# Mixing stage of a soft mixture of experts: 12 slots recomputed and 20 read back, read maxima a tile ahead, last normalisation per four tiles

## The chip, the cores and the metric

One core of a Trainium2 chip. The metric is device time in microseconds of one execution; lower is better. The engines are TensorE (PE, its weight loads PEld), VectorE (DVE), ScalarE (ACT), GpSimd (POOL) and SyncE (SP), which here issues the DMAs. Each works through its own instructions in order, and waits on semaphores for the others.

## The reference

A decoder block over 64 sequences of 128 tokens of 128 features: self attention, cross attention and a soft mixture of experts, each added to its input and followed by a layer norm. The mixture, with 64 experts of 32 slots:

```python
logits = (einsum('tzd,ed->tze', x, phi_w) + phi_b).reshape(t, z, n, p)   # n=64 experts, p=32 slots
D = softmax(logits, axis=3)          # over the slots of an expert
C = softmax(logits, axis=2)          # over the experts of a slot
X_tilde = clip(einsum('tznp,tzd->npd', D, x), -33000., 65000.)
X_tilde = tanh(layernorm(X_tilde))
Y_tilde = einsum('npd,ndH->npH', X_tilde, expert_w) + expert_b[:, None, :]
Y = einsum('tznp,npH->tzH', C, Y_tilde)
out = layernorm(x + Y)
```

## The kernel before

The 8192 tokens are 64 tiles of 128. After attention and cross attention (to about 460 us) the mixture has three stages. **Gathering** (`gather_slots`, to 900 us) computes all logits of a tile in two units, each of 1024 columns (32 experts of 32 slots): logits on TensorE (L1009), maxima on VectorE, their subtraction by a matmul (L1016), exponential on ScalarE (L1046), sum, inverse, product on POOL (L1098), and the weighted sum of tokens. Beside it ScalarE copies 16 of each expert's 32 logits out of the bank (`keep_bank`, L1035, twice a unit, 16 experts of 16 slots each), and SP stores them to HBM (`w.kept`). The first `MADE` = 16 slots are not kept; mixing recomputes their logits.

**Experts** (`run_experts`, to 927 us) normalises and multiplies the 2048 slots; it also does mixing's first steps for tiles 0 and 1.

**Mixing** (`Mix`, `mix_slots`) takes a tile in two halves ("units", u = 2t and 2t + 1) of 16 slots by 64 experts. The first half is recomputed: six matmuls into two banks (`logits`, L1301), maxima over the experts (`peaks`, L1328); the first bank's maxima are subtracted by a matmul (`shift`, L1307), the second bank's by VectorE (L1337); ScalarE takes one exponential of 1024 columns (L1316). The second half is read from HBM (`load`, L1293, 512 KB a tile, two tiles ahead, three buffers): VectorE takes its maxima (L1332), POOL subtracts (`lower`, L1350), ScalarE takes the exponential (L1320). For each half VectorE sums and inverts (`invert_sums`, L1342, L1345), POOL multiplies (`divide`, L1357), TensorE transposes (L1432), ScalarE copies out (L1441), and TensorE multiplies with the experts' outputs (L1425). VectorE adds the residual and takes mean and variance (L1465 to L1471); POOL adds epsilon, raises to -1/2 and makes the shift (L1488, L1491, L1493); ScalarE normalises (L1450, Identity with scale and shift), and SP stores two tiles at a time (L1405).

The order of each engine is written out by hand: all run over steps k, two a tile, and `units(k, lag)` and `tiles(k, lag)` say which unit or tile an operation serves in step k. In the steady state, with t the tile whose exponentials are taken:

- VectorE: sum and inverse of t-1's second half; maxima of t, read maxima of t, subtraction of t; residual and statistics of t-3; sum and inverse of t's first half.
- ScalarE: copy of t-1's first half; both exponentials of t; copy of t-1's second half; Identity of an older tile.
- POOL: both divisions of t-1; subtraction of read logits of t; epsilon, power and shift of an older tile.
- TensorE: logits of t; product of t-2's first half; transposes of t-1's first half; shift of t; product of t-2's second half; transposes of t-1's second half.

An exponential overwrites a buffer that the division two units before has read; transposes have one PSUM tile, and wait for the copy of the unit before.

Of the kernel before, what the change touches and what calls it, by code (L numbers as in the profile page):

```python
# [18 lines left out]
ALU = mybir.AluOpType  # L19
# [15 lines left out]
MADE = SLOTS // 2  # L35
# [1068 lines left out]
def run_experts(nc, w, psX, mix):  # L1104
# [5 lines left out]
    with ExitStack() as ctx:  # L1110
# [23 lines left out]
        def _(dve):  # L1134
# [26 lines left out]
            mix.peaks(dve, 0)  # L1161
            dve.wait_ge(w.be_loaded, 16)
# [10 lines left out]
            mix.peaks(dve, 1)  # L1173

# [90 lines left out]
class Mix:  # L1265
# [7 lines left out]
    def __init__(self, nc, ctx, w, psX):  # L1273
        st = Store(nc, ctx, "mix")
        self.w = w
        self.read = [st.sb(f"read{i}", [128, 2, 16, 32]) for i in range(self.READS)]
        self.high = [st.sb(f"high{i}", [128, 16]) for i in range(2)]
        self.less = [st.sb(f"less{i}", [128, 2, 16, 32]) for i in range(2)]
        self.mx = [st.sb(f"mx{i}", [128, 16], F32R) for i in range(2)]
# [11 lines left out]
    def load(self, sync, t):  # L1291
        reach(sync, self.less_ready, t - self.READS + 1)
# [18 lines left out]
    def exponentials(self, act, t, half):  # L1311
        reach(act, self.c_ready, 2 * t - 1 + half)
        if half == 0:
            act.wait_ge(self.shifted, t + 1)
            act.wait_ge(self.lowered, t + 1)
            act.activation(self.e[0][:].rearrange("t p n -> t (p n)"),  # L1316
                           self.psL[t % 2].rearrange("t i x -> t (i x)"), ACT.Exp).then_inc(self.e_ready, 1)
        else:
            act.wait_ge(self.less_ready, t + 1)
            act.activation(self.e[1][:].rearrange("t p (i n) -> t i p n", i=2), self.less[t % 2][:], ACT.Exp)\  # L1320
                .then_inc(self.e_ready, 1)

    def peaks(self, dve, t):
# [4 lines left out]
        dve.tensor_reduce(mx[:].rearrange("t (i p) -> t i p", i=2),  # L1328
                          self.psL[t % 2].rearrange("t i (p n) -> t i p n", p=8), X, ALU.max).then_inc(self.mx_ready, 1)
        dve.wait_ge(self.loaded[t % self.READS], 16 * (t // self.READS + 1))  # L1330
        reach(dve, self.less_ready, t - 1)
# [3 lines left out]
        dve.wait_ge(self.mx_ready, t + 1)  # L1335
        second = self.psL[t % 2][:, 1, :].rearrange("t (p n) -> t p n", p=8)
        dve.tensor_tensor(second, second, mx[:, 8:16].bitcast(F32).unsqueeze(2).to_broadcast([128, 8, EXPERTS]),  # L1337
                          ALU.subtract).then_inc(self.lowered, 1)
# [8 lines left out]
    def lower(self, pool, t):  # L1347
        pool.wait_ge(self.high_ready, t + 1)
        reach(pool, self.e_ready, 2 * t - 2)
        pool.tensor_tensor(self.less[t % 2][:], self.read[t % self.READS][:],  # L1350
                           self.high[t % 2][:].unsqueeze(1).unsqueeze(3).to_broadcast([128, 2, 16, 32]),
                           ALU.subtract).then_inc(self.less_ready, 1)
# [9 lines left out]
def mix_slots(nc, w, mix, out):  # L1362
# [5 lines left out]
    with ExitStack() as ctx:  # L1368
        st = Store(nc, ctx, "last")
        cT = [st.sb(f"cT{i}", [128, 8, 128]) for i in range(2)]  # L1370
        y = [st.sb(f"y{i}", [128, 128]) for i in range(2)]
        stats = st.sb("stats", [128, 6])
        mv = [st.sb(f"mv{i}", [128, 2]) for i in range(2)]
        veps = st.sb("veps", [128, 1])
        rstd = [st.sb(f"rstd{i}", [128, 1]) for i in range(2)]
        shift = [st.sb(f"shift{i}", [128, 1]) for i in range(2)]
        res = [st.sb(f"res{i}", [128, 2, 128]) for i in range(2)]
# [17 lines left out]
        ORDER = range(UNITS + 9)  # L1395

        @block.sync
        def _(sync):
            for t in range(TILES + 4):
                if t + READS - 1 < TILES:  # L1400
                    mix.load(sync, t + READS - 1)
                if t >= 4 and t % 2 == 0:
                    p = (t - 4) // 2
# [200 lines left out]
```

## Time and profile before

| | us |
|---|---|
| median of 3 runs (lowest, highest) | 1380.32 (1377.62, 1383.22) |
| the profiled execution | 1381.27 |
| its span, first to last instruction | 1379.2 |

| busy, whole span | PE | PEld | DVE | ACT | POOL |
|---|---|---|---|---|---|
| us | 1286.2 | 1050.8 | 1105.5 | 896.5 | 1162.0 |
| share | 93% | 76% | 80% | 65% | 84% |

How to read it: busy times are sums over the instructions of an engine; matmuls are pipelined and their ends are modelled, so that a busy TensorE can hide short waits. A timeline line gives the start, the time from start to end, the engine and line, what is written from what, and in brackets the idle time before it with the engine that ended it. The next instruction of VectorE, ScalarE or POOL may start up to 0.1 us before the end of the one before.

### The profile page before, as it was taken

The numbers are of one execution on the slowest core, as the hardware profiler recorded it, in microseconds if no ns is written. First come the engines' busy times: TensorE is split into PE (matmuls) and PEld (weight loads), VectorE is DVE, ScalarE is ACT, GpSimd is POOL, SyncE is SP. The second block draws the span as 40 slices with busy tenths as digits, with TensorE's granted clock in tenths as the row PEclk, the third lists the DMA queues.
The fourth block names the chain that finished last, engine by engine and source line by source line (L and its number), as shares of the span: only waits on it lengthen the run. The fifth ranks groups of instructions, "written<-read, shape, count | busy, mean of one in ns | idle before, by whom it ended". The sixth has DMA issues, their size and how long they took to land. (4 is left out here: it accounts for less than half of the span.)

```text
span 1379.2 us, 31693 instructions
## 1 busy us (share of the span) xinstructions
PE 1286.2 (93%) x11006; PEld 1050.8 (76%) x11006; DVE 1105.5 (80%) x2462; ACT 896.5 (65%) x1670; POOL 1162.0 (84%) x1044
## 2 busy tenths in 40 slices
PE   6785899999998799999999999969999999999998
PEld 5664677777776577777777777659999999999997
DVE  4997466666666788888888888878999999999996
ACT  3996566666666477767777677645666666666664
POOL 3666587888886599999999999958999999999997
PEclk9997899999999999999999999999999999999999
DMA  4222434434341122222222222212222222232321
GB/s 111 79 83 76 131 112 121 123 111 132 112 122 52 54 92 84 85 89 95 85 84 92 92 85 85 85 60 83 88 86 83 91 79 95 74 100 70 103 70 32
DMA packets 90963, 123.74 MB, mean 90 GB/s; under 512 B 8803, under 2 KB 62628, under 8 KB 90804
## 3 DMA queue, kind: packets, MB, share of 16 engines
q1 hardware_dynamic: 90294, 121.49, 27.9%
q8 instruction: 90, 1.47, 0.5%
q14 instruction: 67, 0.55, 0.1%
q10 hardware_dynamic: 512, 0.23, 0.1%
HBM read 70.41 MB, written 51.33 MB: 88 GB/s over the span
## 5 line engine op out<-in xcount | busy, mean ns | idle before, releaser
L1098 POOL TENSOR_TENSOR gather_d<-gather_e,gather_rinv 128x1024 f32<-128x1024 f32 x128 | 245.2, 1915 | 35.9 <-DVE gather_rinv L1077 35.9
L1357 POOL TENSOR_TENSOR mix_c<-mix_e,mix_rinv 128x1024 f32<-128x1024 f32 x128 | 241.1, 1904 | 17.9 <-DVE mix_rinv L1345 16.0
L1425 PEld LDWEIGHTS last_Y<-kept_phi,last_cT 128*128 128x128 f32 x2048 | 248.3, 192 | 7.2
L1425 PE MATMUL last_Y<-kept_phi,last_cT 128*128 128x128 f32 x2048 | 249.1, 275 | 0.0
L1441 ACT COPY last_cT<-last_T 128x1024 f32<-128x1024 f32 x128 | 128.5, 1004 | 132.4 <-PE last_T L1432 132.4
L920 POOL TENSOR_TENSOR cross_kd<-first_pack,kept_consts 128x624 fp32r<-128x624 f32 x128 | 155.7, 1238 | 59.7 <-DMA first_pack<-first_halves 54.3
L819 DVE TENSOR_REDUCE cross_mx<-cross_S 128x8 fp32r<-128x624 f32 x128 | 103.6, 809 | 107.9 <-PE cross_S L637 107.9
L1342 DVE TENSOR_REDUCE mix_sums<-mix_e 128x16 f32<-128x1024 f32 x128 | 155.8, 1217 | 34.4 <-ACT mix_e L1316 34.0
L1073 DVE TENSOR_REDUCE gather_rsum<-gather_e 128x32 f32<-128x1024 f32 x128 | 156.1, 1220 | 25.8 <-ACT gather_e L1046 25.8
L1092 POOL TENSOR_TENSOR gather_dl<-gather_d,gather_dh 128x512 fp32r<-128x512 f32 x128 | 166.3, 1299 | 0.0
L1035 ACT COPY gather_keep<-gather_L 128x256 f32<-128x256 f32 x256 | 94.8, 370 | 95.7 <-PE gather_L L1009 95.3
L1432 PE MATMUL last_T<-kept_consts,mix_c 128*128 128x128 f32 x1024 | 134.6, 275 | 3.2 <-POOL mix_c L1357 1.1
L1046 ACT ACTIVATE gather_e<-gather_L 128x1024 f32<-128x1024 f32 x128 | 131.1, 1025 | 7.4
L741 ACT ACTIVATE cross_pT<-cross_P 77x1024 f32<-77x1024 f32 x128 | 131.3, 1029 | 0.6 <-PE cross_P L657 0.6
L1023 PE MATMUL slots_X<-gather_d,kept_xres 128*128 128x512 f32 x256 | 130.7, 592 | 0.0
L1350 POOL TENSOR_TENSOR mix_less<-mix_read,mix_high 128x1024 f32<-128x1024 f32 x64 | 122.6, 1916 | 7.4 <-DVE mix_high L1332 4.1
L1432 PEld LDWEIGHTS last_T<-kept_consts,mix_c 128*128 128x128 f32 x1024 | 114.8, 142 | 4.5 <-issue 2.5
L1067 DVE TENSOR_REDUCE gather_mx<-gather_L 128x16 fp32r<-128x512 f32 x128 | 88.6, 692 | 29.6 <-PE gather_L L1009 20.7
L1028 PE MATMUL slots_X<-gather_dh,gather_x2h 128*128 128x512 f32 x128 | 101.0, 789 | 2.9 <-DVE gather_x2l L1083 1.5
L1058 ACT CAST gather_dh<-gather_d 128x512 fp32r<-128x512 f32 x128 | 79.5, 621 | 31.4 <-PE slots_X L1030 19.6
L1069 DVE TENSOR_REDUCE gather_mx<-gather_L 128x16 fp32r<-128x512 f32 x128 | 87.2, 681 | 0.0
L1009 PE MATMUL gather_L<-over_w1h,kept_xh 128*128 128x512 f32 x256 | 81.5, 400 | 4.3 <-ACT gather_e L1046 3.3
(205 smaller groups left out, 2979.6 us busy)
## 6 DMA issues: line engine op xcount, KB each, us to landing
kept_logits<-gather_keep SPq DMA_DIRECT2D x128, 256.0 KB, 2.0
mix_read<-kept_logits SPq DMA_DIRECT2D x64, 512.0 KB, 3.8
first_halves<-first_qk SPq DMA_DIRECT2D x32, 412.0 KB, 3.2
first_pack<-first_halves SPq DMA_DIRECT2D x64, 128.0 KB
first_pack<-first_halves SPq DMA_DIRECT2D x32, 206.0 KB
first_pack<-first_halves SPq DMA_DIRECT2D x64, 78.0 KB
first_xTg<-in_xT SPq DMA_DIRECT2D x16, 256.0 KB, 2.8
kept_xres<-in_x SPq DMA_DIRECT2D x16, 256.0 KB, 3.2
```

The costliest lines, as they stand in the source:

```text
L741: act.activation(pT[n % 2][0:J, hs, :, :], psP[:, hs, :, :], ACT.Exp)\
L920: pool.tensor_tensor(kd[n % 2][:, q], keys[:, q].to_broadcast([128, 2, 4, JP]), w.own.unsqueeze(1).unsqueeze(3).to_broadcast([128, 2, 4, J ...
L1023: pe.matmul(psX[:, 2 * j + 1, :], w.xres[:, rows(u)], dd[u % 4][:, 1, :], start=first, stop=last)\
L1046: act.activation(e[u % 2][:], psL[u % 2][:].rearrange("p i (n s) -> p i n s", n=16), ACT.Exp)\
L1073: dve.tensor_reduce(rsum[u % 2][:].rearrange("p (i n) -> p i n", i=2), e[u % 2][:], X, ALU.add)\
L1092: pool.tensor_tensor(dl[u % 2][:], dd[u % 4][:, 0, :], dh[u % 2][:], ALU.subtract).then_inc(dl_ready, 1)
L1098: pool.tensor_tensor(dd[u % 4][:].rearrange("p i (n s) -> p i n s", n=16), e[u % 2][:], rinv[u % 2][:].rearrange("p (i n) -> p i n", i=2). ...
L1342: dve.tensor_reduce(self.sums[u % 2][:], self.e[u % 2][:], X, ALU.add).then_inc(self.sum_done, 1)
L1357: pool.tensor_tensor(self.cc[u % 2][:], self.e[u % 2][:], self.rinv[u % 2][:].unsqueeze(2).to_broadcast([128, 16, EXPERTS]), ALU.mult)\
L1425: ins = pe.matmul(psY[t % 2][:, 0:128], cT[u % 2][:, c, :], w.yk[:, 8 * (u % 2) + c, :], start=(u % 2 == 0 and c == 0), stop=(u % 2 == 1 a ...
L1432: ins = pe.transpose(psT[:, c, :], mix.cc[u % 2][:, 2 * c:2 * c + 2, :], w.ident)
L1441: act.copy(cT[u % 2][:], psT[:]).then_inc(cT_ready, 1)
```

## The change

`MADE` goes from 16 to 12: gathering keeps 20 slots of each expert (copies of 128x320, 320 KB a store), the matmuls of mixing's logits cover 768 columns (512 and 256), VectorE subtracts the maxima of 256, and a tile's load is 640 KB. The first half's exponential is two instructions: 12 slots from the banks and 4 of the read ones; POOL's subtraction is two as well (4 slots, 16 slots). The read maxima are a method of their own, `highest`, called for tile t+1 behind the subtraction of tile t; POOL subtracts two tiles ahead of the division it follows. Epsilon and power come for four tiles at once on POOL, the shift for four tiles on VectorE two steps later, the four Identities one a tile, eight tiles after, and a store is of four tiles. Buffers of y, mean, rstd and shift are three of four tiles.

```diff
-MADE = SLOTS // 2
+MADE = 12
...
             mix.peaks(dve, 0)
+            mix.highest(dve, 0)
...
     def logits(self, pe, t):
...
-            for i in range(2):
-                ins = pe.matmul(self.psL[t % 2][:, i, :], xs[:, at], ws[:, 512 * i:512 * i + 512],
-                                start=n == 0, stop=n == 2)
+            for i, c in enumerate((slice(0, 512), slice(512, MADE * EXPERTS))):
+                ins = pe.matmul(self.psL[t % 2][:, i, 0:c.stop - c.start], xs[:, at], ws[:, c], start=n == 0, stop=n == 2)
...
     def exponentials(self, act, t, half):
...
-            act.activation(self.e[0][:].rearrange("t p n -> t (p n)"),
-                           self.psL[t % 2].rearrange("t i x -> t (i x)"), ACT.Exp).then_inc(self.e_ready, 1)
+            act.activation(e[:, 0:MADE, :].rearrange("t p n -> t (p n)"), self.made(t), ACT.Exp)
+            act.wait_ge(self.less_ready, 2 * t + 1)
+            act.activation(e[:, MADE:16, :].rearrange("t p (i n) -> t i p n", i=2), less[:, :, 0:16 - MADE, :], ACT.Exp)\
+                .then_inc(self.e_ready, 1)
...
     def peaks(self, dve, t):
...
+        dve.wait_ge(self.mx_ready, t + 1)
+        second = self.made(t)[:, 512:MADE * EXPERTS].rearrange("t (p n) -> t p n", n=EXPERTS)
+        dve.tensor_tensor(second, second, mx[:, 8:MADE].bitcast(F32).unsqueeze(2).to_broadcast([128, MADE - 8, EXPERTS]),
+                          ALU.subtract).then_inc(self.lowered, 1)
+
+    def highest(self, dve, t):
         dve.wait_ge(self.loaded[t % self.READS], 16 * (t // self.READS + 1))
...
         dve.tensor_reduce(self.high[t % 2][:], self.read[t % self.READS][:].rearrange("t i p n -> t p i n"),
                           mybir.AxisListType.XY, ALU.max).then_inc(self.high_ready, 1)
...
     def lower(self, pool, t):
...
+        for p in (slice(0, 16 - MADE), slice(16 - MADE, SLOTS - MADE)):
+            pool.tensor_tensor(self.less[t % 2][:, :, p, :], self.read[t % self.READS][:, :, p, :],
+                               self.high[t % 2][:, p].unsqueeze(1).unsqueeze(3).to_broadcast([128, 2, p.stop - p.start, 32]),
+                               ALU.subtract).then_inc(self.less_ready, 1)
...
# mix_slots, SP: store of four tiles
+                    sync.wait_ge(res_ready, 4 * p + 4)
...
# ScalarE
-                for t in tiles(k, 8):
+                for t in tiles(k, 16):
+                    p, i = t // 4, t % 4
+                    if i == 0:
+                        act.wait_ge(shift_ready, p + 1)
...
# VectorE
                 for t in tiles(k, 0):
                     if t >= EARLY:
                         mix.peaks(dve, t)
+                    if EARLY <= t + 1 < TILES:
+                        mix.highest(dve, t + 1)
+                for p in fours(k, 9):
+                    dve.wait_ge(rstd_ready, p + 1)
+                    dve.scalar_tensor_tensor(out=shift[p % 3][:], in0=mv[p % 3][:, :, 0], scalar=-1.0, in1=rstd[p % 3][:],
+                                             op0=ALU.mult, op1=ALU.mult).then_inc(shift_ready, 1)
                 for t in tiles(k, 7):
...
# POOL
-                for t in tiles(k, 1):
+                for t in tiles(k, -1):
                     if t >= 1:
                         mix.lower(pool, t)
-                for t in tiles(k, 7):
...
+                for p in fours(k, 7):
+                    pool.wait_ge(mv_ready, 4 * p + 4)
+                    pool.tensor_tensor(veps[:], mv[p % 3][:, :, 1], w.eps[:, 0:4], ALU.add).then_inc(ve_done, 1)
+                    pool.wait_ge(ve_done, p + 1)
+                    reach(pool, res_ready, 4 * (p - 2))
+                    pool.tensor_tensor(rstd[p % 3][:], veps[:], w.neg_half[:, 0:4], ALU.pow).then_inc(rstd_ready, 1)
```

`fours(k, lag)` gives group t // 4 in the step in which `tiles(k, lag)` gives the group's last tile.

## Rows read from the trace of the kernel before

**Rows 1.** Busy time by engine of the mixing stretch, tile 2 to tile 63.
```profile
939.60:1364.35 424.75, 424.60 (x3363) 406.06 (x3363) 388.56 (x672) 266.49 (x305) 403.08 (x367) 1.00 0.27 83
```

**Rows 2.** Timeline of VectorE in mixing: start, duration, engine, line, operation, tiles, [idle before].
```profile
1111.89 1.22 DVE L1342 TENSOR_REDUCE mix_sums<-mix_e 128x16 f32<-128x1024 f32 x1 [0.44 <-ACT mix_e L1316]
1113.15 0.25 DVE L1345 RECIPROCAL mix_rinv<-mix_sums 128x16 f32<-128x16 f32 x1
...
1114.76 1.16 DVE L1328 TENSOR_REDUCE mix_mx<-slots_X 128x16 fp32r<-128x1024 f32 x1
1115.84 1.21 DVE L1332 TENSOR_REDUCE mix_high<-mix_read 128x16 f32<-128x1024 f32 x1
1116.96 0.69 DVE L1337 TENSOR_TENSOR slots_X<-slots_X,mix_mx 128x512 f32<-128x512 f32 x1
```

**Rows 3.** Timeline of ScalarE, the same tiles.
```profile
1109.61 1.01 ACT L1441 COPY last_cT<-last_T 128x1024 f32<-128x1024 f32 x1 [1.96 <-PE last_T L1432]
1110.83 1.03 ACT L1316 ACTIVATE mix_e<-slots_X 128x1024 f32<-128x1024 f32 x1 [0.21 <-DVE slots_X L1337]
1112.24 1.06 ACT L1320 ACTIVATE mix_e<-mix_less 128x1024 f32<-128x1024 f32 x1 [0.39 <-POOL mix_less L1350]
1113.21 1.00 ACT L1441 COPY last_cT<-last_T 128x1024 f32<-128x1024 f32 x1
```

**Rows 4.** Timeline of POOL, the same tiles.
```profile
1106.51 3.77 POOL L1357 TENSOR_TENSOR mix_c<-mix_e,mix_rinv 128x1024 f32<-128x1024 f32 x2 [0.15 <-DVE mix_rinv L1345]
1110.24 1.91 POOL L1350 TENSOR_TENSOR mix_less<-mix_read,mix_high 128x1024 f32<-128x1024 f32 x1
1112.11 0.19 POOL L1488 TENSOR_TENSOR last_veps<-last_mv,kept_eps 128x1 f32<-128x1 f32 x1
1112.38 0.55 POOL L1491 TENSOR_TENSOR last_rstd<-last_veps,kept_neg_half 128x1 f32<-128x1 f32 x1
...
1113.48 3.77 POOL L1357 TENSOR_TENSOR mix_c<-mix_e,mix_rinv 128x1024 f32<-128x1024 f32 x2 [0.19 <-DVE mix_rinv L1345]
```

**Rows 5.** Timeline of all engines where the transposes waited for the division.
```profile
1204.15 3.77 POOL L1357 TENSOR_TENSOR mix_c<-mix_e,mix_rinv 128x1024 f32<-128x1024 f32 x2 [0.23 <-DVE mix_rinv L1345]
...
1206.11 0.86 PEld L1432 LDWEIGHTS last_T<-kept_consts,mix_c 128*128 128x128 f32 x8 [0.24 <-POOL mix_c L1357]
...
1207.24 1.01 ACT L1441 COPY last_cT<-last_T 128x1024 f32<-128x1024 f32 x1 [2.02 <-PE last_T L1432]
```

**Rows 6.** Single lines: count, duration min/median/max in ns, first and last start.
```profile
L1185 POOL TENSOR_TENSOR expert_rstd<-expert_veps,kept_neg_half x4: 1007/1014/1038, 904.2 to 910.7; 128x4 f32<-128x4 f32 x4
...
L215 POOL TENSOR_TENSOR first_rstd<-first_veps,kept_neg_half x16: 1007/1409/1425, 34.1 to 126.1; 128x4 f32<-128x4 f32 x16
...
L220 DVE SCALAR_TENSOR_TENSOR first_shift<-first_mv,first_rstd x16: 153/155/1194, 36.4 to 130.4; 128x4 f32<-128x4 f32 x16
```

**Rows 7.** Timeline of all engines around the longest L220.
```profile
129.03 2.51 POOL L920 TENSOR_TENSOR cross_kd<-first_pack,kept_consts 128x624 fp32r<-128x624 f32 x2
...
130.36 1.19 DVE L220 SCALAR_TENSOR_TENSOR first_shift<-first_mv,first_rstd 128x4 f32<-128x4 f32 x1
```

**Rows 8.** Timeline of all engines in the gathering stage.
```profile
701.80 0.59 PE L1016 MATMUL gather_L<-gather_mx,kept_neg_ident 128*128 128x512 f32 x2
...
702.00 0.38 ACT L1035 COPY gather_keep<-gather_L 128x256 f32<-128x256 f32 x1 [0.72 <-PE gather_L L1009]
...
702.43 1.02 ACT L1046 ACTIVATE gather_e<-gather_L 128x1024 f32<-128x1024 f32 x1
```

**Rows 9.** Loads of read logits issued between 925 and 932 us.
```profile
L1293 SPq DMA_DIRECT2D mix_read<-kept_logits x3: 319/320/424, 927.0 to 928.9; - x3
...
DMA to landing us min/median/max: 4.3/4.8/5.2
```

**Rows 10.** Timeline of POOL at the start of mixing: the division of tile 2.
```profile
939.60 3.76 POOL L1357 TENSOR_TENSOR mix_c<-mix_e,mix_rinv 128x1024 f32<-128x1024 f32 x2 [1.87 <-DVE mix_rinv L1345]
```

**Rows 11.** Timeline of ScalarE at the end: the last normalisation.
```profile
1375.82 0.49 ACT L1450 ACTIVATE last_res<-last_y,last_shift,last_rstd 128x128 f32<-128x128 f32 x1 [3.93 <-POOL last_shift L1493]
```

More of the change, by code:

```diff
@@ L1275, in __init__ @@
         self.w = w
[L1276 to L1279, printed above, removed]
+        self.read = [st.sb(f"read{i}", [128, 2, SLOTS - MADE, 32]) for i in range(self.EARLY)]
+        self.high = [st.sb(f"high{i}", [128, SLOTS - MADE]) for i in range(2)]
+        self.less = [st.sb(f"less{i}", [128, 2, SLOTS - MADE, 32]) for i in range(2)]
+        self.mx = [st.sb(f"mx{i}", [128, MADE], F32R) for i in range(2)]
         self.e = [st.sb(f"e{i}", [128, 16, EXPERTS]) for i in range(2)]
@@ L1312, in exponentials @@
         reach(act, self.c_ready, 2 * t - 1 + half)
+        less, e = self.less[t % 2], self.e[half]
         if half == 0:
@@ L1369, in mix_slots @@
         st = Store(nc, ctx, "last")
+        mix.read += [st.sb(f"read{i}", [128, 2, SLOTS - MADE, 32]) for i in range(EARLY, READS)]
         cT = [st.sb(f"cT{i}", [128, 8, 128]) for i in range(2)]
-        y = [st.sb(f"y{i}", [128, 128]) for i in range(2)]
+        y = [st.sb(f"y{i}", [128, 4, 128]) for i in range(3)]
         stats = st.sb("stats", [128, 6])
[L1373 to L1377, printed above, removed]
+        mv = [st.sb(f"mv{i}", [128, 4, 2]) for i in range(3)]
+        veps = st.sb("veps", [128, 4])
+        rstd = [st.sb(f"rstd{i}", [128, 4]) for i in range(3)]
+        shift = [st.sb(f"shift{i}", [128, 4]) for i in range(3)]
+        res = [st.sb(f"res{i}", [128, 4, 128]) for i in range(2)]
         psT = st.ps("T", [128, 8, 128])
@@ L1393, in tiles, with fours @@
             return [(k - lag) // 2] if (k - lag) % 2 == 0 and 0 <= k - lag < UNITS else []
-        ORDER = range(UNITS + 9)
+        def fours(k, lag):
+            return [t // 4 for t in tiles(k, lag) if t % 4 == 3]
+        ORDER = range(UNITS + 15)
         @block.sync
         def _(sync):
-            for t in range(TILES + 4):
+            for t in range(TILES + 12):
                 if t + READS - 1 < TILES:
                     mix.load(sync, t + READS - 1)
-                if t >= 4 and t % 2 == 0:
-                    p = (t - 4) // 2
-                    sync.wait_ge(res_ready, 2 * p + 2)
-                    sync.dma_start(out[p * 256:(p + 1) * 256, :].rearrange("(b s) d -> s b d", b=2), res[p % 2][:])\
+                if t >= 12 and t % 4 == 0:
+                    p = (t - 12) // 4
+                    sync.wait_ge(res_ready, 4 * p + 4)
+                    sync.dma_start(out[p * 512:(p + 1) * 512, :].rearrange("(b s) d -> s b d", b=4), res[p % 2][:])\
                         .then_inc(stored[p % 2], 16)
             for i in range(2):
-                sync.wait_ge(stored[i], 16 * (TILES // 4))
+                sync.wait_ge(stored[i], 16 * (TILES // 8))
         @block.tensor
@@ L1445, in _ @@
                         mix.exponentials(act, t, 1)
[L1446 to L1451 removed]
+                for t in tiles(k, 16):
+                    p, i = t // 4, t % 4
+                    if i == 0:
+                        act.wait_ge(shift_ready, p + 1)
+                        reach(act, stored[p % 2], 16 * (p // 2))
+                    act.activation(res[p % 2][:, i, :], y[p % 3][:, i, :], ACT.Identity, bias=shift[p % 3][:, i:i + 1],
+                                   scale=rstd[p % 3][:, i:i + 1]).then_inc(res_ready, 1)
         @block.vector
```

44 lines of the change are left out of this document (14 added, 30 removed).

## The prediction

> **What bounds the kernel now.** I read the slices of the page first: no stage stands out, but the diff touches the code of only three, gathering (to 900 us), experts (to 927) and mixing (927 to the end). So I took the busy time of the mixing stretch, then the timeline of each engine over two tiles, then the releasers of the waits. The stretch from the start of tile 2's division to that of tile 63's is 424.75 us, 61 tiles of 6.963 us, and TensorE looks busy in 424.60 of it [rows 1]. That row alone would make TensorE the bound. It is not free to be it: matmul busy time hides short waits, and in one place the trace shows the wait itself, 0.24 us of the weight load for the transposes on the division [rows 5].
>
> Two rings through the engines close in almost the same time.
>
> The **maxima ring** is the one that holds. VectorE sums e (1111.89), inverts (1113.15), sums the second half, takes the maxima (1114.76), the maxima of the read logits (1115.84) and subtracts (1116.96) [rows 2]. ScalarE's next first-half exponential starts when the subtraction is done: its row says it waited for slots_X of VectorE [rows 3], and the next sum waits 0.44 us for that exponential [rows 2]. All of it stands in one row, once per tile.
>
> The **transpose ring** lies just under it: POOL divides tile t-1's first half, TensorE transposes it, ScalarE copies it out, and only behind this copy, in ScalarE's order, stands tile t's first exponential; then sum, inverse, division of tile t. Hop by hop: division start to transposes 1.96, transposes to copy 1.13 (both where TensorE really waited [rows 5]); copy to exponential 1.01 less an overlap of 0.09 (the 1.06 us exponential is followed after 0.97 [rows 3]) = 0.92; exponential 1.03, sum 0.03 later [rows 2, 3]; sum to inverse 1.26; inverse to division 0.33 [rows 2, 4]. Sum 6.66. In the trace the exponential starts 1.22 after the copy, not 0.92: that 0.30 is this ring's slack, and it is 6.96 - 6.66.
>
> POOL works 5.60 on two divisions and the subtraction, then 1.37 on three small operations, the end of which (rinv at 1113.40, division at 1113.48) is a short wait [rows 2, 4].
>
> **The change part by part.** *Maxima and subtraction of read logits a tile ahead.* This takes the read maxima (1.12 from start to start) out of the maxima ring: after the subtraction VectorE now does them while ScalarE works, and its 0.44 us wait has cover. What is late next is the transpose ring, for it contains neither. It gets longer by one thing: the first exponential is now two instructions, 768 columns from the bank and 256 from SBUF. Two rows of the gathering stage, 0.38 for 256 and 1.02 for 1024 columns, give 0.83 ns a column [rows 8]; so 1.03 - 0.21 = 0.82, start to start 0.73, and 1.06 - 0.64 = 0.42 for the other: 1.15 for 1.03. **Ring: 6.66 + 0.12 = 6.78 us.** At least 6.66, if splitting is free.
>
> *12 recomputed slots.* A quarter less for the logits' matmuls, which can only shorten TensorE's 6.96. VectorE reads 768 + 256 + 1280 columns for maxima, subtraction and read maxima instead of 1024 + 512 + 1024, 256 fewer at up to 1.14 ns (1.16 us for 1024 [rows 2]): at most 0.29 less; the subtraction now follows the maxima it needs directly, about 0.12 more by the hop from sum to inverse (0.04 after its end instead of 0.08 before). Neither is in the ring, but the read maxima are ready 4.50 - 0.29 + 0.12 = 4.33 us after the first half's inverse starts (from 1113.15 to the subtraction's end at 1117.65 it was 4.50).
>
> *POOL's subtraction in two pieces.* 0.19 for one column and 1.91 for 1024 [rows 4] make 1.68 ns a column: 0.62 for 256, less an overlap of 0.04, and 1.87: 2.45 for 1.87. It is released 0.08 after the read maxima, at inverse + 4.41, which is division + 4.08; POOL's own order would let it start at division + 3.73. So POOL waits 0.35 here that it does not now, and is free at division + 6.53, 0.25 before the ring wants the next division: in a plain tile it is hidden.
>
> *Sum, power and shift per four tiles.* Three small operations leave every tile; in every fourth, sum and power of four columns stand between the subtraction and the next division. The sum takes 0.27 to the power's start [rows 4]. The power: 1.01 in the experts' stage, 1.41 mostly in attention [rows 6]; I take 1.01, the nearer stage, start to start 0.97. So that division starts at 6.53 + 0.27 + 0.97 = **7.77 us** after the one before, 0.99 later than the ring alone, and this is not made up: the ring has a lag of one tile, so everything behind moves. Without POOL's new wait it would be 7.42. 15 of the 61 tiles have such a group (the sixteenth is behind the last tile). 46 x 6.78 + 15 x 7.77 = 428.4 for 424.75: **+3.7 us** (from -1.5, with 7.42, to +9.7, with the power of 1.41).
>
> *The shift on VectorE* has two inputs in SBUF. Its form took 0.15 us mostly, but once 1.19 [rows 6]: it began just into a POOL operation, and ended with it [rows 7]. The Trainium skill, "SBUF — State Buffer", section "Who interferes with whom", says that a VectorE instruction with two SBUF inputs contends with a GpSimd instruction that reads SBUF and that the later one blocks fully; these rows agree. In the changed kernel it comes right behind the read maxima, at inverse + 4.33, inside POOL's second division in the tile after a group (inverse + 3.2 to + 5.1). Held until that ends, and with 0.9 for adding and statistics behind it, VectorE is ready at inverse + 6.1, and the late exponential comes at + 6.5: hidden, with 0.4 to spare. If the cover goes, every excess counts fifteen times.
>
> *Identity and store per four tiles* come a tile each in ScalarE's wait for transposes, as now; the store waits for results nine tiles old, ahead of a load whose buffer is freed later still: nothing.
>
> *Start of mixing.* VectorE's first instruction is now the read maxima of tile 2, and POOL subtracts for tile 2 ahead of tile 1's division; both wait for a load that is issued when the stage begins, at 927.0, and three such landed after 4.3 to 5.2 [rows 9]. 927.0 + 4.8 + maxima 1.5 + 0.1 + 2.45 = 935.8; tile 2's division 6.78 later, 942.6, for 939.60 [rows 10]: **+3.0** (2.5 to 4).
>
> *End.* Power 1.01 for 0.55, and four Identities in a row behind it instead of one, three times 0.40 (0.49 busy less overlap [rows 11]): **+1.7**; the store of twice the bytes adds tenths, which I leave out.
>
> *Gathering* keeps 20 slots: each copy 320 columns for 256, +0.05. The copy beside the logits ends at 702.38, and the exponential waits for TensorE's shift until 702.39 [rows 8]: the overlap of 0.09 hides 0.05. I take 0; if both copies counted, 128 x 0.11 = 14. The experts' stage is bound by its chain of normalisations: 0.
>
> Sum: 3.7 + 3.0 + 1.7 = +8.4 us on the profiled execution's 1381.27, that is 1389.7. The median of the runs is 0.95 below that execution: **1388.7 us**.
>
> **The rivals.** (A) *The group falls into time that POOL waits anyway*, and only the ring counts: 61 x 6.78 = 413.6, -11.2, with start and end -6.5: 1374; if the split exponential is free too, 61 x 6.66, -18.5 and +4.7: 1366.5. Not slower. It decides if POOL is free more than 1.24 us before the ring's next division. Against it: POOL is free only 0.25 before (0.6 without the new wait). For it: the power's width-4 price here is from another stage.
> (B) *VectorE's shift is held over two POOL instructions*, to the subtraction's first piece or its end: 0.2 to 2.3 us late for the sum, fifteen times, middle +15: 1404. For it the row of 1.19, against it that this one ended with one instruction.
> (C) *The power takes 1.41*: 15 x 0.4, 1395. In attention VectorE ran other kinds of work beside it.
> (D) *Gathering pays* half or all of the longer copies: +7 to +14, 1396 to 1403. Against it rows 8.
> (E) *TensorE does not get shorter* (the change does not do what it says there) and really is the bound at 6.96: 46 x 6.96 + 15 x 7.77 is +12.0, with start and end 1397. For it its busy row; against it that a quarter of the columns goes.
>
> **How the numbers follow.** A measurement of this kernel tells about 0.5%, 6.9 us, from no change: below 1373.4 is faster, above 1387.2 slower. The forecast 0.55, with its own range 1382 to 1395; three fifths of that are above 1387.2: 0.32 slower, 0.23 same. A 0.19: 0.09 faster, 0.10 same. B 0.10, C 0.06, D 0.06, E 0.04, all slower. Faster 0.09, same 0.33, slower 0.58. The range leaves out A's lower half and B's upper part: 1377 to 1399.
>
> **What would show it.** Divisions of the first halves 6.8 apart in three tiles and about 7.8 in the fourth (right), or even at 6.8 (A); TensorE idle some 1 us before the transposes behind each group; the exponential starting right behind its copy with no wait for VectorE's subtraction; POOL waiting about 0.35 for the read maxima; tile 2's division at 942 to 943; the shift on VectorE taking 0.2 to 1.9. Unchanged gathering to within 1 us. The prediction is wrong if tiles come faster than 6.66 apart, if the power takes under 0.7, or if the first exponential no longer waits behind the copy.

## The result, and the profile after

The changed kernel takes **1384.72 us** (median of 16 runs, 1381.92 to 1387.65), the kernel before 1380.04 beside it: a ratio of 1.0037, 95% interval 1.0029 to 1.0046. That is slower, and clear of the noise, but by less than the 0.5% up to which the prediction speaks of no change. The forecast was +8.4 us, measured are +4.7 between the medians; between the two profiled executions the span grew by 5.4 (1384.6 for 1379.2).

Where the 5.4 lie, read from the starts of the divisions of the first halves (POOL's multiplication by the inverse, once a tile): up to tile 2's, 942.81 for 939.60 [rows 10], +3.2; from there to tile 63's, 425.67 for 424.75, +0.9; from there to the end of the span, 16.1 for 14.85, +1.3. The middle is the interesting part, for it is a gain and a loss of the same size. Of the 62 intervals between divisions from tile 1 to tile 63, 47 are 6.73 or 6.74 us and 15 are 7.73 or 7.74: a plain tile is 0.23 shorter than the old 6.96, and one in four is 0.77 longer.

Timeline of POOL after: the start of mixing, a group of four with a plain tile behind it, and tile 63.

```profile
933.63 2.48 POOL L1359 TENSOR_TENSOR mix_less<-last_read,mix_high 128x256 f32<-128x256 f32 x2 [3.03 <-DVE mix_high L1345]
936.07 3.76 POOL L1366 TENSOR_TENSOR mix_c<-mix_e,mix_rinv 128x1024 f32<-128x1024 f32 x2
...
942.81 3.76 POOL L1366 TENSOR_TENSOR mix_c<-mix_e,mix_rinv 128x1024 f32<-128x1024 f32 x2 [0.53 <-DVE mix_rinv L1353]
...
1102.65 3.76 POOL L1366 TENSOR_TENSOR mix_c<-mix_e,mix_rinv 128x1024 f32<-128x1024 f32 x2 [0.21 <-DVE mix_rinv L1353]
1106.69 2.48 POOL L1359 TENSOR_TENSOR mix_less<-mix_read,mix_high 128x256 f32<-128x256 f32 x2 [0.27 <-DVE mix_high L1345]
1109.13 0.20 POOL L1510 TENSOR_TENSOR last_veps<-last_mv,kept_eps 128x4 f32<-128x4 f32 x1
1109.41 1.01 POOL L1513 TENSOR_TENSOR last_rstd<-last_veps,kept_neg_half 128x4 f32<-128x4 f32 x1
1110.38 3.76 POOL L1366 TENSOR_TENSOR mix_c<-mix_e,mix_rinv 128x1024 f32<-128x1024 f32 x2
1114.10 2.48 POOL L1359 TENSOR_TENSOR mix_less<-mix_read,mix_high 128x256 f32<-128x256 f32 x2
1117.11 3.76 POOL L1366 TENSOR_TENSOR mix_c<-mix_e,mix_rinv 128x1024 f32<-128x1024 f32 x2 [0.53 <-DVE mix_rinv L1353]
...
1368.48 3.76 POOL L1366 TENSOR_TENSOR mix_c<-mix_e,mix_rinv 128x1024 f32<-128x1024 f32 x2 [2.97 <-DVE mix_rinv L1353]
```

A division that waited for VectorE's inverse (0.21, 0.53) was set by the ring. The one at 1110.38 waited for nothing that VectorE made: POOL came to it straight from the power. So the ring sets plain tiles, POOL's own order the tile with the group.

The ring itself, hop by hop behind the late division at 1110.38: TensorE's transposes, ScalarE's copy and exponentials, VectorE's sum and inverse.

```profile
1112.34 1.09 PE L1446 MATMUL last_T<-kept_consts,mix_c 128*128 128x128 f32 x8 [0.92 <-POOL mix_c L1366]
```

```profile
1113.47 1.01 ACT L1455 COPY last_cT<-last_T 128x1024 f32<-128x1024 f32 x1 [3.44 <-PE last_T L1446]
1114.38 0.82 ACT L1318 ACTIVATE mix_e<-slots_X 128x768 f32<-128x768 f32 x1
1115.08 0.42 ACT L1320 ACTIVATE mix_e<-mix_less 128x256 f32<-128x256 f32 x1
...
1380.24 1.65 ACT L1465 ACTIVATE last_res<-last_y,last_shift,last_rstd 128x128 f32<-128x128 f32 x4 [3.84 <-DVE last_shift L1481]
```

```profile
932.07 1.49 DVE L1345 TENSOR_REDUCE mix_high<-last_read 128x20 f32<-128x1280 f32 x1 [6.11 <-DMA last_read<-kept_logits]
...
1113.26 0.91 DVE L1481 SCALAR_TENSOR_TENSOR last_shift<-last_mv,last_rstd 128x4 f32<-128x4 f32 x1
...
1115.53 1.22 DVE L1350 TENSOR_REDUCE mix_sums<-mix_e 128x16 f32<-128x1024 f32 x1 [0.62 <-ACT mix_e L1320]
1116.78 0.25 DVE L1353 RECIPROCAL mix_rinv<-mix_sums 128x16 f32<-128x16 f32 x1
```

From division to transposes, to copy, to first exponential, to sum, to inverse, to the next division: 1.96 + 1.13 + 0.91 + 1.15 + 1.25 + 0.33 = 6.73. TensorE stands idle 0.92 us ahead of these transposes, so it doesn't set this tile, and the plain tiles take the same 6.73; the first exponential has no wait for VectorE any more, where before it had 0.21 [rows 3].

The waits between 1000 and 1300 us say the same in four lines (us in all, times, longest): TensorE's waits come 11 times, once for each group in that stretch.

```profile
PEld last_T L1446 <- POOL mix_c L1366: 12.2, 11, 1.1
POOL mix_c L1366 <- DVE mix_rinv L1353: 10.3, 32, 0.5
PE last_T L1446 <- POOL mix_c L1366: 10.1, 11, 0.9
POOL mix_less L1359 <- DVE mix_high L1345: 8.7, 32, 0.4
```

Busy time by engine after, gathering and the stretch that answers to [rows 1]; columns: stretch, length, then PE, PEld, DVE, ACT, POOL, each with its number of instructions, then granted clock, DMA share and GB/s.

```profile
480.00:900.00 420.00, 417.20 (x1600) 300.99 (x1598) 360.02 (x552) 305.37 (x552) 393.24 (x249) 1.00 0.29 106
...
942.80:1368.40 425.60, 411.85 (x3359) 394.17 (x3358) 382.93 (x686) 259.00 (x362) 395.14 (x272) 1.00 0.30 99
```

TensorE is no longer busy throughout the stretch (411.85 of 425.60): the 13.75 missing are the waits behind the fifteen groups, and in the plain tiles it still looks busy. In gathering its busy time is what it was (416.95 before), though each of ScalarE's two copies per unit went from a mean of 370 ns to 424.

### The profile page after: what moved, and what is told of

It reads as the page before. It is cut to its first block and busy times, and to the rows that moved or that the text cites. A ratio compares the mean times of both kernels' runs of the same rounds, so it can differ in the third digit from the quotient of the medians.

```text
span 1384.6 us, 31556 instructions
## 1 busy us (share of the span) xinstructions
PE 1275.3 (92%) x11006; PEld 1040.9 (75%) x11006; DVE 1100.2 (79%) x2478; ACT 903.9 (65%) x1734; POOL 1154.5 (83%) x948
## 5 line engine op out<-in xcount | busy, mean ns | idle before, releaser
L1439 PEld LDWEIGHTS last_Y<-kept_phi,last_cT 128*128 128x128 f32 x2048 | 244.1, 192 | 4.4
L1350 DVE TENSOR_REDUCE mix_sums<-mix_e 128x16 f32<-128x1024 f32 x128 | 152.4, 1190 | 34.5 <-ACT mix_e L1320 34.5
L1035 ACT COPY gather_keep<-gather_L 128x320 f32<-128x320 f32 x256 | 108.5, 424 | 95.9 <-PE gather_L L1009 95.6
L1359 POOL TENSOR_TENSOR mix_less<-mix_read,mix_high 128x256 f32<-128x256 f32 x86 | 107.0, 1265 | 16.1 <-DVE mix_high L1345 12.7
```

The lines of the kernel that those rows point to most:

```text
L1350: dve.tensor_reduce(self.sums[u % 2][:], self.e[u % 2][:], X, ALU.add).then_inc(self.sum_done, 1)
L1439: ins = pe.matmul(psY[t % 2][:, 0:128], cT[u % 2][:, c, :], w.yk[:, 8 * (u % 2) + c, :], start=(u % 2 == 0 and c == 0), stop=(u % 2 == 1 a ...
```

## The experiments

All were timed beside the kernel before; a ratio is to that kernel, with its 95% interval. Theory and rivals stand in each expectation. Unless said otherwise, each is an edit of the changed kernel (1384.7).

**The group of four, left out.** Does the sum and power of four columns cost its whole length?

```
-  for p in fours(k, 7):   # POOL: veps = var + eps; rstd = veps ** -0.5
...
-  in1=rstd[p % 3][:]          +  in1=w.eps[:, 0:4]
-  scale=rstd[p % 3][:, i:i+1] +  scale=w.eps[:, i:i+1]
```

> GpSimd's group (sum with eps, power) is left out: the result is scaled by a constant in place of the inverse root of the variance. Everything else of the changed kernel stays, the shift on VectorE and the four Identities too. My theory (the group is paid in full, the 6.735 us ring sets every other tile): all divisions 6.73 to 6.74 apart, TensorE without the 0.92 us wait of every fourth tile, steady part 425.7 - 15 x 1.0 = 410.8; with the power gone from the tail too (-1.0) about 1369 against 1384.7 of the changed kernel. Rival 1, the group is only where a delay of the shift, the four Identities or the store shows: divisions of every fourth tile still 7.3 or more apart, 1376 to 1385. Rival 2, another engine's own work (TensorE or VectorE) is close below the mean of 6.98: tiles at 6.85 to 6.98, 1377 to 1385.

Measured: 1369.7, ratio 0.9919 (0.9907 to 0.9932). 60 of 62 intervals are 6.73 or 6.74; the other two, 7.61 and 8.25, are the first two, at the start of mixing. The medians differ by 15.0 us, the profiled executions by 16.7: 14.6 between tiles 3 and 63, where the fifteen long tiles are gone, 1.4 at the end, where the power is gone too, and 0.7 ahead of tile 3. So the group is paid in full, one microsecond fifteen times, and past the start nothing else in the change makes a long tile.

**Maxima two tiles ahead.** Is POOL's 0.27 us wait for the read maxima part of that microsecond?

```
-  if EARLY <= t + 1 < TILES: mix.highest(dve, t + 1)
+  if EARLY <= t + 2 < TILES: mix.highest(dve, t + 2)
```

> The maxima of the read logits are taken two tiles ahead and not one. My theory: GpSimd no longer waits 0.27 us for them before its subtraction, so the division behind a group comes about 7.45 and not 7.73 us after the one before, plain tiles stay at 6.73 to 6.74 (there the wait was slack): 15 x -0.28 = -4.2, and about +0.7 at the start of mixing, where a second maximum stands in VectorE's way: 1381. Rival, the wait is only a place where slack shows, GpSimd's own order sets the group's tile: 7.73 stays, 1384.7 to 1385.5.

Measured: 1381.71, ratio 1.0009 (0.9999 to 1.0019). The fifteen long intervals are 7.42 or 7.43 in place of 7.73, the others unchanged. POOL there:

```profile
1100.89 3.76 POOL L1366 TENSOR_TENSOR mix_c<-mix_e,mix_rinv 128x1024 f32<-128x1024 f32 x2 [0.53 <-DVE mix_rinv L1353]
1104.61 2.49 POOL L1359 TENSOR_TENSOR mix_less<-mix_read,mix_high 128x256 f32<-128x256 f32 x2
...
1108.31 3.76 POOL L1366 TENSOR_TENSOR mix_c<-mix_e,mix_rinv 128x1024 f32<-128x1024 f32 x2
```

In a plain tile POOL now waits 0.53 for the inverse, where it waited 0.27 and 0.22: the same slack, in one place. The wait that the lookahead brought costs 0.31 per group and nothing elsewhere.

**Sum and power in every tile again**, one column each.

```
-  for p in fours(k, 7):   ...  veps[:], mv[:, :, 1] ... rstd[p % 3][:]
+  for t in tiles(k, 7):   ...  veps[:, i:i+1], mv[:, i, 1:2] ... rstd[p % 3][:, i:i+1]
```

> Sum with eps and power again in every tile, one column wide, with the shift still once in four on VectorE; the rest of the change stays. My theory: GpSimd then has 3.73 (two divisions) + 0.27 (wait for the maxima) + 2.45 (subtraction) + 0.27 + 0.51 = 7.2 us in every tile and sets it: 61 x 7.2 = 439, tail about -1: 1384.7 + 13.6 - 1 = about 1397. Rival A (the prediction's rival A in another dress): one narrow power falls into GpSimd's slack, tiles at 6.73 to 6.80, 1370 to 1374. Rival B: it makes no difference how the same columns are grouped, 1384 to 1386.

Measured: 1385.68, ratio 1.0033 (1.0021 to 1.0044). My figure was 11 us too high, and the rival that it makes no difference has the time, but for another reason: nearly all tiles take 6.94 to 7.06; only the first interval and the last are 6.74.

```profile
1102.32 3.76 POOL L1366 TENSOR_TENSOR mix_c<-mix_e,mix_rinv 128x1024 f32<-128x1024 f32 x2
1106.15 2.49 POOL L1359 TENSOR_TENSOR mix_less<-mix_read,mix_high 128x256 f32<-128x256 f32 x2
1108.59 0.20 POOL L1512 TENSOR_TENSOR last_veps<-last_mv,kept_eps 128x1 f32<-128x1 f32 x1
1108.87 0.55 POOL L1515 TENSOR_TENSOR last_rstd<-last_veps,kept_neg_half 128x1 f32<-128x1 f32 x1
1109.38 3.76 POOL L1366 TENSOR_TENSOR mix_c<-mix_e,mix_rinv 128x1024 f32<-128x1024 f32 x2
```

POOL is the bound, with 6.95 of its own. My mistake was to add the 0.27 wait on top in every tile: that wait is counted from the inverse, and a division that starts later than the inverse allows uses it up (some 0.1 and 0 in turns).

**16 and 16 slots**, everything else of the change kept: what are the 12 worth?

```
-  MADE = 12
+  MADE = SLOTS // 2        # one first exponential, one piece of POOL's subtraction
```

> 16 slots recomputed and 16 read, as before the change, with the maxima ahead and the group of four kept: one exponential for the first half, one piece of GpSimd's subtraction. My theory: TensorE's own work, 6.93 to 6.96 us a tile, becomes the bound of plain tiles (its part was 424.60 of 424.75 in the kernel before), and the group's tile gets shorter, 7.2 to 7.45, since GpSimd subtracts 1024 and not 1280 columns: 46 x 6.94 + 15 x 7.35 = 429.5, 1388.5. Rival, TensorE's busy time was only waiting in disguise: the ring without the split exponential, 6.62 to 6.66, and a group's tile of 7.2: 46 x 6.64 + 15 x 7.2 = 413.4, 1372. A third, that 12 slots are worth nothing either way: 1383 to 1386.

Measured: 1384.92, ratio 1.0028 (1.0018 to 1.0038), where the version with 12 has 1.0037 (1.0029 to 1.0046): no difference clear of the noise. The tiles are as the first theory said, but it missed one kind of them.

```profile
1102.52 3.77 POOL L1363 TENSOR_TENSOR mix_c<-mix_e,mix_rinv 128x1024 f32<-128x1024 f32 x2 [0.72 <-DVE mix_rinv L1350]
...
1109.95 3.76 POOL L1363 TENSOR_TENSOR mix_c<-mix_e,mix_rinv 128x1024 f32<-128x1024 f32 x2
...
1116.60 3.77 POOL L1363 TENSOR_TENSOR mix_c<-mix_e,mix_rinv 128x1024 f32<-128x1024 f32 x2 [0.93 <-DVE mix_rinv L1350]
...
1123.52 3.77 POOL L1363 TENSOR_TENSOR mix_c<-mix_e,mix_rinv 128x1024 f32<-128x1024 f32 x2 [0.71 <-DVE mix_rinv L1350]
```

7.43 with the group, 6.65 behind it, then 6.92 to 6.95. TensorE's busy row is full (425.60 of 425.60), and it has no wait in plain tiles, where POOL waits 0.72 for the inverse, VectorE 0.38 for the exponential and ScalarE 2.65 for the transposes: so 6.93 is TensorE's own work with 16 slots, as far as a busy row can tell. It works on while the division is late, so the tile behind a group is free of it, and there the bare ring shows: 6.64 or 6.65. Two things hide here what 12 slots are worth: this tile gives back 0.28 of each group's cost, and the group's own tile is 0.30 shorter than with 12 (7.43 for 7.73), since POOL subtracts fewer columns. Four tiles add up to 27.94 with 16 slots and to 27.92 with 12.

**The lookahead undone**, 12 slots and the group of four kept.

```
   maxima of the recomputed logits of t
+  maxima of the read logits of t            # VectorE: in the middle again
   subtraction of t
-  maxima of the read logits of t + 1
-  for t in tiles(k, -1): mix.lower(pool, t) +  for t in tiles(k, 1): mix.lower(pool, t)
```

> The maxima of the read logits stand again between a tile's own maxima and its subtraction, and GpSimd subtracts them for the same tile, in the place in its order that it had; 12 and 20 slots and the group of four stay. My theory after the result: with 12 slots the maxima ring is 4.50 - 0.29 + 0.28 - 0.3 = 4.2 us from inverse to exponential and 2.4 on to the next inverse, about 6.6, under the transpose ring's 6.735, so plain tiles stay at 6.73 to 6.75 without the lookahead; GpSimd finds the maxima ready, a group's tile is 7.45 (-0.27 x 15 = -4), and the start is as in the kernel before (-3): 1377.5. Rival, the prediction's own first step (the maxima in the ring are what holds the kernel, and taking them out is what shortens a tile): plain tiles 6.9 to 7.0, the group on top, 61 x 6.95 + 15 x 0.7: 1392 to 1396.

Measured: **1412.14**, ratio 1.0231 (1.0217 to 1.0245). Both theories fail: two plain tiles in three take 7.46, longer than either ring (the one behind a group 6.87, the group's 8.05). The waits of this kernel name a third one (the same stretch and columns as above):

```profile
ACT mix_e L1324 <- POOL mix_less L1361: 44.1, 40, 1.4
...
DVE mix_sums L1352 <- ACT mix_e L1324: 26.7, 41, 0.9
POOL mix_c L1368 <- DVE mix_rinv L1355: 26.3, 60, 0.6
```

The second exponential waits for POOL's subtraction, the second sum for that exponential. VectorE's timeline closes the ring:

```profile
1111.14 1.22 DVE L1352 TENSOR_REDUCE mix_sums<-mix_e 128x16 f32<-128x1024 f32 x1 [0.63 <-ACT mix_e L1324]
...
1112.57 0.90 DVE L1335 TENSOR_REDUCE mix_mx<-slots_X 128x12 fp32r<-128x768 f32 x1
1113.38 1.47 DVE L1347 TENSOR_REDUCE mix_high<-last_read 128x20 f32<-128x1280 f32 x1
```

Subtraction of the read logits (starts 1107.47) to second exponential (1110.05) 2.58, to the sum 1.09, to the maxima 1.43, to the read maxima 0.81, to the next subtraction (1114.93) 1.55: 7.46. In the kernel before the same ring adds up to 2.00 + 1.10 + 1.42 + 1.08 + 1.29 = 6.89 [rows 2 to 4] (its second sum starts at 1113.34; the last term is the read maxima's 1.21 and the 0.08 to a subtraction that waits for them), 0.07 under its tile: neither the prediction nor the expectation had it. The lookahead cuts it; without it the longer subtraction and read maxima of 20 slots make the kernel 27 us slower than the changed one.

**The lookahead alone**, put into the kernel before.

```
-  the read maxima of t between the maxima and the subtraction of t
+  the read maxima of t + 1 behind the subtraction of t; POOL's subtraction likewise
```

> The kernel before with the first part of the change alone: maxima of the read logits, and GpSimd's subtraction, a tile ahead; 16 and 16 slots, sum, power and shift in every tile. Theory of the prediction's first step (the read maxima in the maxima ring are what holds a tile): 61 tiles at 6.66 to 6.93, 1362 to 1379. My theory now: with 16 slots TensorE's own 6.93 lies 0.03 under the old tile, and GpSimd, whose own order is 6.8, gets a wait of up to 0.5 for maxima that now come after the subtraction: 6.8 + 0.5 less its own lateness, alternating with 6.93 or so, a mean of about 7.1: 1380.5 + 61 x 0.15 + 1 = about 1391. A third, that it makes no difference: 1378 to 1383.

Measured: 1383.93, ratio 1.0034 (1.0022 to 1.0046). The prediction's first step by itself gains nothing and loses a third of a percent: tiles are 6.94 or 6.95 and 7.00 to 7.03 in turns. POOL sets them:

```profile
1106.77 1.91 POOL L1353 TENSOR_TENSOR mix_less<-mix_read,mix_high 128x1024 f32<-128x1024 f32 x1 [0.23 <-DVE mix_high L1340]
...
1109.78 3.76 POOL L1360 TENSOR_TENSOR mix_c<-mix_e,mix_rinv 128x1024 f32<-128x1024 f32 x2
```

No division between 1000 and 1300 us waits for the inverse. POOL's own order of 6.78, with a wait of 0.17 and 0.23 in turns for maxima that now stand later in VectorE's order, makes 6.95 and 7.01. My sign was right and my size too large: I had that wait at up to 0.5. This run doesn't show TensorE's bound, though its busy row is full here too (425.60 of 425.60). The 6.93 of the runs with 16 slots is what would have come next, 0.03 under the old tile.

**POOL lightened without a group**: eps on VectorE, a one-column power in every tile, maxima one and then two tiles ahead.

```
+  dve.tensor_scalar(veps[:, i:i + 1], mv[p % 3][:, i, 1:2], EPS, None, ALU.add)
...
-  for p in fours(k, 7):
...
-    pool.tensor_tensor(veps[:], mv[p % 3][:, :, 1], w.eps[:, 0:4], ALU.add)
...
-    pool.tensor_tensor(rstd[p % 3][:], veps[:], w.neg_half[:, 0:4], ALU.pow)
+  for t in tiles(k, 7):
...
+    pool.tensor_tensor(rstd[p % 3][:, i:i + 1], veps[:, i:i + 1], w.neg_half[:, 0:1], ALU.pow)
...
-  mix.highest(dve, t + 1)
+  mix.highest(dve, t + 2)     # the second version only
```

> The same, but the maxima of the read logits only one tile ahead, as in the changed kernel. My theory: GpSimd's wait for the maxima (0.27) comes back in those tiles in which its division was on time, 3.73 + 0.27 + 2.45 + 0.51 = 6.96, and is used up in the tile after, 6.73: a mean of about 6.85, 1384.7 - 61 x 0.13 - 0.5 = 1376.5. Rival, the wait is slack even here: 6.735 everywhere, 1369. Other rival, the wait counts in every tile: 6.96, 1383.

> Maxima of the read logits two tiles ahead; eps is added on VectorE (one operand and a constant), and GpSimd takes the power of one column in every tile; the shift stays once in four tiles. My theory, as mended by the run with the power in every tile: GpSimd's own order then has 3.73 + 2.45 + 0.51 = 6.69 us a tile and no wait, under the ring's 6.735, so no tile is long: 61 x 6.735 = 410.8 for 425.7, start -0.3, power in the tail -0.5: 1384.7 - 14.9 - 0.8 = 1369. Rival, some 0.1 to 0.3 us of GpSimd come on top in every tile (a wait for VectorE's addition, or VectorE's order grown too long): 6.85 to 7.0, 1377 to 1386.

Measured: one ahead 1377.6, ratio 0.9976 (0.9964 to 0.9987), intervals of 6.73 to 6.99; two ahead **1372.41**, ratio 0.9936 (0.9924 to 0.9949), 46 intervals of 6.73 or 6.74, 13 of 6.78 or 6.79, and three longer, two of them at the start. The theories hold within 1.1 and 3.4 us. The second version comes within 3 us of the one with no power at all.

**The order at the start of mixing**, alone and in that version.

```
   divide(1)
+  mix.lower(pool, 2)          # was ahead of divide(1); VectorE's maxima moved likewise
```

> Only the order at the start of mixing: VectorE takes the maxima of tile 2's read logits behind the sums of tile 1, and GpSimd subtracts them behind tile 1's divisions; all later tiles as in the changed kernel. My theory: tile 1's division no longer waits for the load and comes at about 932.4, tile 2's at about 939 for 942.81, the rest moves with it: 1384.7 - 3.8 = 1381. Rival, the load of tile 2 (landing about 932) holds tile 2 in either order: 942 to 943, 1384 to 1385.

> The version with maxima two tiles ahead, eps on VectorE and a narrow power in every tile, and at the start of mixing VectorE takes the maxima of tiles 2 and 3 behind the sums of tile 1, and GpSimd subtracts those of tile 2 behind tile 1's divisions. My theory, from the run with that order alone (tile 2's division 1.6 earlier): GpSimd has two subtractions in a row before tile 2's division, which then comes no earlier than 941, where this version had 940.8: 0 to -1, 1371.5 to 1372.4. Rival, the gain of 1.6 adds: 1370.8 or less.

Alone: 1385.47, ratio 1.0038 (1.0026 to 1.0051), no gain in the median. The profile shows why not 3.8:

```profile
932.61 3.76 POOL L1366 TENSOR_TENSOR mix_c<-mix_e,mix_rinv 128x1024 f32<-128x1024 f32 x2 [2.86 <-DVE mix_rinv L1353]
936.33 2.48 POOL L1359 TENSOR_TENSOR mix_less<-last_read,mix_high 128x256 f32<-128x256 f32 x2
938.78 2.48 POOL L1359 TENSOR_TENSOR mix_less<-mix_read,mix_high 128x256 f32<-128x256 f32 x2
941.22 3.76 POOL L1366 TENSOR_TENSOR mix_c<-mix_e,mix_rinv 128x1024 f32<-128x1024 f32 x2
```

Tile 1's division comes 3.5 earlier as expected, but two subtractions follow it and tile 2's is only 1.6 earlier. In the second version: **1369.47**, ratio 0.9926 (0.9911 to 0.9942), under the 1371.5 to 1372.4 of the theory and in the rival's range. Against 0.9936 without the new order the intervals overlap, so the times alone leave open whether it gains there. The two profiles speak for a gain: tile 3's division is 2.1 earlier with the new order (946.80 for 948.87), though tile 0's came 1.5 later (920.51 for 918.97). Of the versions that leave nothing out it has the lowest time, ahead of both kernels.

**The version with maxima two ahead and a power in every tile, with 16 slots**, and then with VectorE's shift moved. The order at the start is the changed kernel's.

> The version with maxima two tiles ahead, eps on VectorE and a narrow power in every tile, with 16 and 16 slots in place of 12 and 20. My theory: TensorE's own 6.93 sets every tile (6.77 with 12): 1372.4 + 61 x 0.16 = 1382. So 12 slots are worth 10 us where no group of four is in the way, though they were worth nothing beside it. Rival, the unsplit exponential makes tiles of 6.66 and the fewer slots are worth nothing: 1366 to 1373.

Measured: 1394.0, ratio 1.0106 (1.0092 to 1.0119), against 1372.4 with 12: 12 us above my figure. Plain tiles are 6.93 as expected, but fourteen take 8.09 or more. ScalarE, VectorE and POOL in one of them:

```profile
1116.82 1.03 ACT L1318 ACTIVATE mix_e<-slots_X 128x1024 f32<-128x1024 f32 x1
```

```profile
1116.67 1.52 DVE L1478 SCALAR_TENSOR_TENSOR last_shift<-last_mv,last_rstd 128x4 f32<-128x4 f32 x1
...
1118.98 0.15 DVE L1493 TENSOR_SCALAR last_veps<-last_mv 128x1 f32<-128x1 f32 x1
1119.05 1.21 DVE L1347 TENSOR_REDUCE mix_sums<-mix_e 128x16 f32<-128x1024 f32 x1
```

```profile
1116.26 1.91 POOL L1356 TENSOR_TENSOR mix_less<-mix_read,mix_high 128x1024 f32<-128x1024 f32 x1
1119.21 0.54 POOL L1512 TENSOR_TENSOR last_rstd<-last_veps,kept_neg_half 128x1 f32<-128x1 f32 x1 [1.04 <-DVE last_veps L1493]
1120.63 1.90 POOL L1363 TENSOR_TENSOR mix_c<-mix_e,mix_rinv 128x1024 f32<-128x1024 f32 x1 [0.88 <-DVE mix_rinv L1350]
```

The shift began 0.41 into POOL's subtraction and ended with it, at 1118.19; the sum of eps stood behind it on VectorE, and POOL's power waited 1.04 for that. My first reading was that this wait makes the long tile; then the shift behind the sum of eps should cost nothing:

```
-  shift; addition of the residual, statistics, eps
+  addition of the residual, statistics, eps; shift
```

> The version with 16 slots, maxima two tiles ahead and a narrow power in every tile, with one thing moved: VectorE's shift stands behind the sum of eps and not ahead of the residual's addition. What is open is why every fourth tile of that version took 8.08 us. My theory: the shift is held until GpSimd's subtraction, during which it was issued, has ended (1.52 us), and the sum of eps and GpSimd's power wait behind it. Moved behind the sum of eps it may still be held (some 0.4 to 0.6 us) but nothing of GpSimd's waits for it: all tiles at 6.93 to 6.95, 1394.0 - 15 x 0.87 = 1381, 1380 to 1383. Rival, the eight-microsecond tile comes from something else of every fourth tile (four Identities, the store of 256 KB, the wait for results): it stays, 1392 to 1395.

Measured: 1382.44, ratio 1.0015 (1.0006 to 1.0024). The time is the expected one, the tiles are not all: fourteen are 7.15 and the fourteen behind them 6.71, where I had 6.93 to 6.95 throughout.

```profile
1111.51 1.03 ACT L1318 ACTIVATE mix_e<-slots_X 128x1024 f32<-128x1024 f32 x1
```

```profile
1112.29 0.58 DVE L1492 SCALAR_TENSOR_TENSOR last_shift<-last_mv,last_rstd 128x4 f32<-128x4 f32 x1
1112.80 1.21 DVE L1347 TENSOR_REDUCE mix_sums<-mix_e 128x16 f32<-128x1024 f32 x1
```

These rows correct my reading. In both versions a plain tile's sum starts 1.06 after its exponential. In the long tiles it starts 2.23 after it (1119.05), then, with the shift moved, 1.29 (1112.80), without a wait for ScalarE: VectorE's own order is late behind the held shift. The excess of 1.17 and 0.23 is that of the tiles, 1.16 (8.09 for 6.93) and 0.22. POOL's wait for eps isn't the cause: behind it, the division at 1120.63 still waited 0.88 for the inverse. The move helps because the shift begins later in POOL's subtraction and is held 0.58 in place of 1.52.

The remaining 10 us to the version with 12 slots (1372.4, its shift not moved) are in the main TensorE's 6.93 for 6.74, for 7.15 and 6.71 have 6.93 as their mean. So 12 slots are worth some 10 us once the group of four is gone.

## Why the prediction was right, and where it was off

**The case was the forecast one.** A plain ring with a group of four on top of it, a dearer start and a dearer end; slower, but by 0.37%, inside the 0.5% where the prediction had put 0.33 of its chance; the 0.58 for more than that did not come.

**The step that was mis-sized** is "Ring: 6.66 + 0.12 = 6.78 us". It came out at 6.735. The split exponential went from its start to the sum in 1.15 (1114.38 to 1115.53) where the prediction's terms make 0.73 + 0.42 + 0.03 = 1.18, and two hops were 0.01 shorter each. The unsplit ring is measured too, 6.64 to 6.65 in the run with 16 slots, so the split costs 0.09, not 0.12. 45 ns over 46 plain tiles are 2.1 us, and the group's tile, which POOL sets, was 0.04 shorter fifteen times, 0.6: together the error of the steady part (+3.7 forecast, +0.9 measured).

**The group** was forecast 7.77 us apart and 0.99 late; measured 7.73 and 1.00. The power took 1.01 as taken, so rival C falls. The run without the group has none of the fifteen long tiles, and the run with maxima two ahead gives back 15 x 0.31, so rival A, that POOL's waits would swallow it, falls too. POOL's new wait was 0.27 for 0.35.

**The maxima ring** was rightly named, and rightly gone: no wait of the exponential for VectorE is left. That it held "once per tile" is a little too much. In the kernel before, ScalarE's wait for the subtraction comes in 33 of the 43 tiles between 1000 and 1300 us (7.3 us in all).

The runs with 16 slots show what the prediction only grazed, that TensorE stood 0.03 behind (6.93 for 6.96); the gain of 0.23 a tile needed both parts, the lookahead to open the ring and 12 slots to move TensorE out of the way. Rival E falls with the plain tiles of 6.73, under its 6.96. The third ring, through POOL's subtraction and the second exponential, was overlooked; the lookahead cuts it, so the forecast did not suffer.

**VectorE's shift** was held 0.91 us behind the group, from 1113.26 into POOL's second division, which ended at 1114.14, and it was hidden: VectorE still waited 0.62 for the exponential (0.4 to spare was forecast). Rival B, the hold over two POOL instructions, came in none of the runs. The loss that it feared is real all the same, and it is the prediction's own sentence on the cover: in the version with 16 slots a hold over one instruction, 1.52 us, was more than VectorE had to spare, so the next sum came 1.17 late and the tile took 1.16 longer, fourteen times.

**Start, end, gathering.** Tile 2's division was forecast at 942.6 and came at 942.81, but 0.8 us of the +3.2 was there before mixing began (its first transposes start at 927.85 for 927.02); that leaves 2.4 for the new order. The read maxima waited for the load until 932.07; that load was issued at 927.80, when the stage began, 4.3 us before. The end was +1.3 for +1.7. Gathering paid nothing for its longer copies that can be seen: tile 0's division, the first behind it, starts between 918.97 and 920.97 in the nine profiles with 12 slots and between 919.16 and 921.01 in the five with 16, the kernel before among them. So rival D, 7 us or more, falls.

## What to carry to other kernels

When one ring is opened, add up every other path that returns to its own start, TensorE's own work and the rings through each engine's order among them: here the next were 0.03, 0.07 and 0.3 us under the first, so the lookahead alone could gain 0.03 a tile at most, and lost by the wait that it brought POOL; the rest of the change without it lost more. Work batched into one tile of four is paid in full there if the engine has less slack per tile than the batch is long, while the same work spread one piece a tile fits into that slack; what decides is the engine's own order per tile against the ring (6.69 against 6.735: all but free; 6.95: the bound). A wait that an engine shows in an undisturbed tile must not be added to its order in every tile when that order becomes the bound, since lateness uses it up; a single long tile behind one on time does pay it (0.31 a group here). An instruction that is held on one engine costs only what it takes beyond that engine's own wait in the tile, so a small move of it can be worth 12 us (1394.0 to 1382.4).

## What the runs showed of the hardware

How long VectorE's shift (two inputs in SBUF, 4 columns) took went with where it began in a POOL instruction. It took 0.15 us where POOL was waiting (one ahead, eps on VectorE), 0.48 where it began 0.15 into a subtraction piece of 0.61 (two ahead, eps on VectorE), 0.91 where it began 1.01 into a division of 1.90 (the changed kernel), and 0.58 and 1.52 where it began 1.35 and 0.41 into a subtraction of 1.91 (the two last versions). In each of these four it ended within 0.03 us of the end of POOL's instruction and was not held on into the next one, the bad end of rival B. The Trainium skill, "SBUF — State Buffer", section "Who interferes with whom", says that the first of two such instructions has the shared ports for its whole length and the later one is blocked fully; the runs agree. They also show that it wasn't held into POOL's next instruction, though in the changed kernel that one followed without a wait and began 0.06 us before the shift's end.
